# A product of two quantised tensors moves from VectorE to GpSimd, as 32-bit integers

## The edit

The gate level, the up level and their product become 32-bit integers, in SBUF and, for the product, in HBM. The multiplication becomes an instruction of GpSimd, which waits for both inputs and for a free product buffer. VectorE keeps the sigmoid's quantisation, the gate level and the reduction, and waits for the product of two units before where it overwrites a gate buffer. ScalarE's wait for a free up buffer goes by GpSimd's semaphore. The fourth phase reads integers.

```diff
-    p_d = nc.dram_tensor("product_scratch", (NCH * FT // 2, P, 2 * CH), F32).ap()
+    p_d = nc.dram_tensor("product_scratch", (NCH * FT // 2, P, 2 * CH), I32).ap()
...
-        gz = [sb(f"dz{i}", [P, G], I16) for i in range(2)]
-        uq = [sb(f"du{i}", [P, G], I16) for i in range(2)]
-        pr = [sb(f"dp{i}", [P, G], F32) for i in range(3)]
+        gz = [sb(f"dz{i}", [P, G], I32) for i in range(2)]
+        uq = [sb(f"du{i}", [P, G], I32) for i in range(2)]
+        pr = [sb(f"dp{i}", [P, G], I32) for i in range(3)]
...
+            def body(u, q, i):
+                par = q % 2
+                gp.wait_ge(v_z, u + 1)
+                gp.wait_ge(a_u, u + 1)
+                if not before(u, 3):
+                    gp.wait_ge(st[q % 3], 16 * (i * 2 + q // 3))
+                    gp.wait_ge(v_m, u - 2)
+                nc.gpsimd.tensor_tensor(pr[q % 3][:], gz[par][:], uq[par][:], ALU.mult).then_inc(g_p, 1)
+
+            steps(gp, body)
...
             def quantise_sigmoid(u, q):
                 dve.wait_ge(a_s, u + 1)
+                if not before(u, 2):
+                    dve.wait_ge(v_z, u - 1)
                 vec.tensor_scalar(sq[q % 2][:], gf[q % 3][:], 65536.0, 65535.0, ALU.mult, ALU.min).then_inc(v_q, 1)
 
             def reduce_product(u, q):
-                dve.wait_ge(v_p, u + 1)
+                dve.wait_ge(g_p, u + 1)
...
                 dve.wait_ge(v_q, u + 1)
+                if not before(u, 2):
+                    dve.wait_ge(g_p, u - 1)
                 vec.scalar_tensor_tensor(out=gz[par][:], in0=sq[par][:], scalar=sc[:, CS:CS + 1], in1=gq[q % 3][:],
                                          op0=ALU.mult, op1=ALU.mult).then_inc(v_z, 1)
                 if not before(u, 1):
                     reduce_product(u - 1, q - 1)
-                dve.wait_ge(v_z, u + 1)
-                dve.wait_ge(a_u, u + 1)
-                if not before(u, 3):
-                    dve.wait_ge(st[q % 3], 16 * (i * 2 + q // 3))
-                    dve.wait_ge(v_m, u - 2)
-                vec.tensor_tensor(pr[q % 3][:], gz[par][:], uq[par][:], ALU.mult).then_inc(v_p, 1)
...
-                    act.wait_ge(v_p, u - 1)
+                    act.wait_ge(g_p, u - 1)
...
-        pf = [[sb(f"ef{i}_{h}", [P, G], F32) for h in range(NP)] for i in range(2)]
+        pf = [[sb(f"ef{i}_{h}", [P, G], I32) for h in range(NP)] for i in range(2)]
```

More of the change, by code:

```diff
@@ L1242, in feed_forward_phases @@
         a_q, a_s, v_q, v_z = sem("d_q"), sem("d_s"), sem("d_vq"), sem("d_vz")
-        p_u, a_u, v_p, v_m = sem("d_pu"), sem("d_au"), sem("d_vp"), sem("d_vm")
+        p_u, a_u, g_p, v_m = sem("d_pu"), sem("d_au"), sem("d_gp"), sem("d_vm")
         block = stack.enter_context(nc.Block())
@@ L1264, in store @@
             def store(u, q):
-                sp.wait_ge(v_p, u + 1)
+                sp.wait_ge(g_p, u + 1)
                 sp.dma_start(p_d[u], pr[q % 3][:]).then_inc(st[q % 3], 16)
```

## What the kernel has to compute

```python
def act_qdq(x):                       # one scale for the whole tensor
    scale = max(max(abs(x)) / 32767, 1e-12)
    return clip(round(x / scale), -32768, 32767) * scale

x    = act_qdq(x)
up   = act_qdq(x @ lpbq_dequant(w_up).T)
gate = act_qdq(x @ lpbq_dequant(w_gate).T)
sig  = clip(round(sigmoid(gate) * 65536), 0, 65535) / 65536
gate = act_qdq(gate * sig)
o    = act_qdq(gate * up)
return o @ lpbq_dequant(w_down).T
```

## The kernel as it stood

| | |
|---|---|
| median of 3 runs | 3031.57 us (3030.29 to 3032.36) |
| profiled execution, span | 3031.8 us |
| TensorE / VectorE / ScalarE / GpSimd busy in the span | 91% / 73% / 36% / 20% |
| third phase: first and last start of a product | 2371.4 and 2756.8 us |
| 2500 to 2600 us: TensorE, VectorE, ScalarE, GpSimd busy | 68.77, 100.00, 81.32, 0.00 us |
| the same stretch: share of the DMA engines, GB/s moved | 0.77, 260 |
| ScalarE in one unit: integer gate, sigmoid, integer up | 1138 + 1149 + 1114 ns |
| smallest GpSimd operation in the trace (128 x 2, f32), mean | 221 ns |
| phase that follows, 2732 to 3032 us: TensorE, VectorE busy | 262.10, 197.31 us |

### Profiler output for the unedited kernel

How to read it: one execution, slowest core, us unless ns; L and a number is a source line. 1 busy time by engine, 2 the same in 40 slices (tenths; PEclk the granted TensorE clock), 3 DMA queues, 4 the chain that set the end, 5 groups by cost and what they waited for, 6 DMA issues and landing times. The chain is left out here.

```text
span 3031.8 us, 56473 instructions
## 1 busy us (share of the span) xinstructions
PE 2749.6 (91%) x19748; PEld 2021.5 (67%) x19748; DVE 2224.9 (73%) x4235; ACT 1088.4 (36%) x1550; POOL 620.9 (20%) x781
## 2 busy tenths in 40 slices
PE   2899999999999999999999997999999666665999
PEld 1788888888888888888888873444444222224888
DVE  5677766777667776677767765877877899997665
ACT  1223233232332323333233322222222788884333
POOL 2333333333333333333333320000000000000000
PEclk9999999999999999999999998999999999997999
DMA  2010100101001010010100103333333677777997
GB/s 81 16 35 30 34 29 30 34 30 34 29 30 34 30 34 29 30 34 30 34 29 30 34 22 104 129 128 137 138 138 118 207 257 257 260 258 263 339 332 263
DMA packets 137759, 311.56 MB, mean 103 GB/s; under 512 B 14464, under 2 KB 55168, under 8 KB 137728
## 3 DMA queue, kind: packets, MB, share of 16 engines
q1 hardware_dynamic: 114688, 244.04, 24.0%
q10 hardware_dynamic: 23040, 67.12, 5.5%
HBM read 160.03 MB, written 151.07 MB: 103 GB/s over the span
## 5 line engine op out<-in xcount | busy, mean ns | idle before, releaser
L1106 PE MATMUL ps<-R,wh 128*128 (+1 forms) x1536 | 459.1, 380 | 14.4 <-DVE R L1034 14.4
L1355 PE MATMUL ps<-R,wh 128*128 (+1 forms) x768 | 245.9, 383 | 124.1 <-ACT du L1338 115.3
L904 PE MATMUL ps<-Vbd,expT 128*128 128x136 f32 (+1 forms) x2560 | 308.1, 279 | 0.7 <-ACT expT L675 0.7
L904 PEld LDWEIGHTS ps<-Vbd,expT 128*128 128x128 f32 (+1 forms) x2560 | 301.9, 190 | 1.7 <-ACT expT L675 0.9
L1106 PE MATMUL ps<-R,wl 128*128 (+1 forms) x768 | 292.2, 380 | 0.0
L769 PE MATMUL ps<-q2T,KBD 128*128 128x256 f16 (+1 forms) x1920 | 288.0, 273 | 0.5 <-ACT mrow L705 0.5
L1106 PEld LDWEIGHTS ps<-R,wh 128*128 128x128 f16 x1536 | 150.8, 98 | 197.3 <-DVE R L1034 14.8
L675 ACT ACTIVATE expT<-ps 128x512 f32<-128x512 f32 (+1 forms) x320 | 191.1, 597 | 156.3 <-PE ps L770 156.3
L1355 PEld LDWEIGHTS ps<-R,wh 128*128 128x128 f16 x768 | 75.3, 98 | 249.7 <-ACT du L1338 109.0
L1501 PE MATMUL ps<-wh,eh 128*128 128x256 f16 x768 | 210.6, 274 | 30.6 <-DVE el L1482 30.6
L1073 ACT ACTIVATE gs<-ps 128x1024 f32<-128x1024 f32 x96 | 98.3, 1024 | 340.7 <-PE ps L1106 340.7
(11 more groups left out here) (192 smaller groups left out, 6245.4 us busy)
## 6 DMA issues: line engine op xcount, KB each, us to landing
gate_scratch<-gs ACTq DMA_DIRECT2D x96, 512.0 KB, 3.8
df<-gate_scratch SPq DMA_DIRECT2D x96, 512.0 KB, 4.0
product_scratch<-dp SPq DMA_DIRECT2D x96, 512.0 KB, 2.9
ef<-product_scratch SPq DMA_DIRECT2D x96, 512.0 KB, 6.2
xin<-in_x SPq DMA_DIRECT2D x64, 256.0 KB, 2.6
x_scratch<-x SPq DMA_DIRECT2D x64, 256.0 KB, 2.1
xn_scratch<-xn3T SPq DMA_DIRECT2D x128, 128.0 KB, 1.7
xf<-xn_scratch SPq DMA_DIRECT2D x64, 256.0 KB, 4.0
```

The lines of the kernel that those rows point to most:

```text
L904: last = te.matmul(ps[:, 6 + t, g * NG:(g + 1) * NG], expT[0:rows, c, g, t * P:(t + 1) * P], Vbd[par][0:rows, c, g].rearrange("p h i -> p ...
L1106: last = nc.tensor.matmul(o, lhs[:, w, col:col + P], r[:, part, :], start=(k == 0 and q == 0), stop=(k == KC - 1 and q == 2))
L1355: last = nc.tensor.matmul(o, lhs[:, 1, col:col + P], x3[:, part, :], start=(k == 0 and pas == 0), stop=(k == KC - 1 and pas == 2))
```

## Measured

The edit cost 0.71% of the run time.

The changed kernel took 3053.24 us (median of 4 runs, 3050.43 to 3055.61), the kernel before 3031.97 us in the same session. The ratio is 1.0071 with a 95% interval of 1.0056 to 1.0085: slower by 21 us. The profiled execution spans 3052.0 us, against 3031.8.

A forecast was written before the change was run, and what follows sets the result against it. A ring of product, quantise and gate was taken to bound the third phase: 4.3 us against 4.06, 24 us longer over 95 steps; with a little above that sum for slower integers, 3060 us, range 3010 to 3135.

The forecast's parts named there:

- the reading of the attention phase: Attention phase: a pair of SBUF scalings behind a 1.26 us GpSimd operation takes 1.66 us, not 0.70; quantisation expected to wait likewise.
- The product's length: Third phase, GpSimd: 1024 elements estimated at about 2.3 us, scaled from 1.26 us for 512 f32 elements.
- a fear of 3 us for integers: GpSimd's product: integer products may be slower than f32 additions; at 3 us each they would add some 90 us.
- The ring: Third phase: product, quantise, gate and handovers in turn, 4.3 us per unit against 4.06, 24 us longer over 95 steps.
- the margin added on top for slower integers: Whole kernel: likeliest time put a little above the plain sum, as integer products may be slower than f32 additions.
- The way to a faster kernel: Third phase: no waiting, or product near 1.9 us; ScalarE's 3.40 us sets the period, about 2972 us; chance of faster 0.17.
- the last phase, bound by TensorE: Last phase: should not notice integers in its input; no time was added for it.

## Looking back

### Why the prediction was right

**Main cause.** GpSimd's product takes 2.35 us, and while it runs VectorE can neither quantise the sigmoid from SBUF nor compute the gate level. Product, quantisation and gate therefore follow one another in a ring, 4.227 us per unit of 128 x 1024 elements against 4.057 for the four VectorE instructions before. That is 16.2 of the 20.2 us by which the profiled execution grew. It was isolated by a pair of kernels that differ in where the sigmoid lies and in the wait that goes with it (ScalarE writes the next sigmoid only when VectorE has read the last): both with a third buffer for the up levels and with each product's store queued behind the next load, the kernel took 3053.57 us with the sigmoid in SBUF and 2990.97 us with it in PSUM. With the sigmoid in PSUM the quantisation ran unheld under the product, 1.21 us each, and units came 3.574 us apart instead of 4.235. GpSimd was not held in turn: the 96 products of the changed kernel took 2344 to 2365 ns.

The step that carried the forecast was the reading of the attention phase: a pair of scalings from SBUF that begins just behind a GpSimd operation takes 1.66 us instead of 0.70, so the same would happen to the quantisation. It did: 0.68 us became 1.32 on average, and it ended 0.55 us behind the product's end however early it had begun. The Trainium skill, "SBUF — State Buffer", section "Who interferes with whom", says that a VectorE instruction which reads one operand through two ports, or has two SBUF inputs, cannot run beside a GpSimd instruction that reads SBUF, and that VectorE's reductions are free of it. This trace agrees: the reduction kept 1.21 us under the product, and the gate, with two SBUF inputs, took 2.45 us instead of 1.27 in the one unit where it met a product in the changed kernel. Through how many ports the quantisation reads no run shows; 0.68 us from SBUF against 1.21 us from PSUM fits two.

**The product's length** was estimated at 2.3 us by scaling a 512-element f32 addition, with a fear of 3 us for integers. It measured 2.355 us, so the fear did not come true; the same product in floats was not run on GpSimd, so what integers cost there is not isolated. Elsewhere the integers had no price either: with the types changed alone and the product on VectorE the kernel took 3032.78 us, ratio 1.0000 (0.9990 to 1.0009).

**The ring** was put at 4.3 us, 24 us in all (its four terms, 2.3 + 0.61 + 1.28 + 0.1, add up to 4.29 us, or 22 us; the rest is rounding), and measured 4.227 us, 16.2 us in all. The mis-sized term is the quantisation: 0.61 us behind the product were counted, 0.47 were needed (0.55 to its end, less 0.08 that the gate's record overlaps). Its record had begun already when the product ended. The product, 0.05 us longer than counted, made up for a part.

**The seam was left out.** At the passage to the next phase 5.2 us were lost that the forecast does not have. After an elementwise operation GpSimd needed 9.3 us before it began the reduction over partitions that opens that phase; 4.0 us of it showed, the rest was covered by loads that the phase waits for anyhow. The other 1.1 us is the last product, longer than on VectorE. One addition of 128 x 2 elements behind the last product, added to the kernel before, had the same effect: the reduction began 9.9 us late, and the kernel took 3037.78 us, ratio 1.0016 (1.0007 to 1.0026). That this omission and the oversized ring pull opposite ways is luck, and it is why the sum came close; the margin added on top for slower integers put the forecast of 3060 us above the measured 3053.24.

**The way to a faster kernel** was described as about 3.4 us per unit set by ScalarE if nothing were held, 2972 us (4.06 - 3.40 is 0.66 us per unit, which gives 2969 us; the rounded 0.6 us gives 2975). That was too simple. With only the quantisation freed (sigmoid in PSUM, three up buffers) the kernel took 3041.29 us and units 4.080 us, because each gate load queued behind the store of a product. Only with the store moved behind the load did 3.574 us appear. Even there the gate still waits for the product (median 1.34 us instead of 1.27), and VectorE's three remaining instructions alone need about 3.45 us, more than ScalarE's 3.40.

**That the last phase, bound by TensorE, would not notice integers** held: its quantisation takes 746 ns (median) on integers and took 747 on floats.

### What to carry to other kernels

Before giving GpSimd an elementwise operation that reads SBUF, list VectorE's instructions that would fall under it: one with two SBUF inputs, or a fast scaling from SBUF to SBUF, waited here until it had ended, so such work adds to VectorE's instead of overlapping it. A scaling that reads PSUM, and reductions from SBUF, filled the gap here; it may pay to make an instruction slower by itself (1.21 instead of 0.69 us) to make it free of the wait. A busy share of 100% proves nothing here, since waiting of this kind is recorded as busy: in the kernel with three up buffers, each store behind the next load and the sigmoid in SBUF, VectorE counts as busy for all of 2400 to 2700 us, while its quantisation takes 1965 ns on average against 683. Compare the mean duration of one instruction before and after.

### What was not expected of the hardware

The reduction over partitions on GpSimd, 0.38 us long, is preceded by two instructions that set the engine up wherever an elementwise operation came before it in these traces. The line for the seam of the changed kernel:

```profile
L1427 POOLq MODIFY_POOL_CONFIG  x2: 11/11/11, 2777.8 to 2777.9; - x2
```

From these to its start it took 6.1 us after the attention phase of the kernel before (1840.4 to 1846.5) and 9.3 us at the seam of the changed kernel (2777.9 to 2787.2). Where another reduction over partitions came before it, as at the seam of the kernel before, the two are absent. They stand on the way back as well: the changed kernel's first product has them at 2360.1 us, but it waited for the gate until 2370.4, so what they cost there does not show. The Trainium skill, "GPSIMD Engine Reference", section "2.1 Instruction dispatch", gives about 6 us for the first call of freshly loaded code. The 6.1 us agree, the 9.3 us are longer, and no run here shows why.

A held VectorE instruction needed less after the product's end than its whole length by itself: 0.55 us of 0.68 for the quantisation and 1.08 of 1.27 for the gate.
